# Rebuilding the start-up of an attention and FFN kernel: order of fills, loads and vector work

### Which function is being tuned?

```
xn = layernorm(x)                        # x: 16 x 2048 x 1024, no affine
q, k, v = xn@Wq, xn@Wk, xn@Wv            # 16 heads of 64
beta = sigmoid(xn@Wb + bb)               # 16 per token
q, k = l2norm(q), l2norm(k)              # per head
s = (q @ k^T) * beta[key token] * tril # no softmax
att = (s @ v) @ Wo
w = sign(weights)                        # >= 0 is +1, else -1
y = clip(xn @ w^T * scale + bias, -100, 100)
out = x + att + y
```

### What does the change do?

- Values and FFN of tiles 0 to 3 are filled in slices: values in groups of slices (0 to 3, 4 and 5, 6 and 7) for tiles 0, 1 and then 2, 3; the FFN's slices 0 to 2 the same way, then slices 3 to 7 over all four tiles. Keys are filled over tiles 0 to 2, queries over tiles 0 and 1.
- The beta logits of the four tiles come ahead of the FFN; VectorE adds their bias after its first sign.
- The beta weight is laid out by the host as 128 rows of 128 values in place of 1024 rows of 16, and loaded in one transfer of that shape.
- The FFN bias (512 KB) moves from the synchronous queue to GpSimd's, behind the FFN weights. x tiles 4 and 5 wait for Wk slice 3 instead of Wv slice 7.
- On ScalarE and VectorE the next tile's squares and head sums are put between those of a tile and its factor; the statistics of tiles 4 and 5 stand together behind the FFN additions; the four clips move behind the first masked scores.

```diff
--- before.py
+++ after.py
@@ -73,10 +73,8 @@
     add(("x", 3), 7, "x_turned", 4)
     for t in range(LEAD):
         first("v", "v_ev", t)
-    for t in range(2):
-        first("y", "y_ev", t)
     add(("b", 0), 7, "z_done", 1)
-    for t in range(2, LEAD):
+    for t in range(LEAD):
         first("y", "y_ev", t)
     for t in range(LEAD):
         first("k", "kh_done", t)
@@ -143,7 +141,7 @@
     wk_hbm = nc.dram_tensor("wk", [D, D], F32, kind="ExternalInput").ap()
     wv_hbm = nc.dram_tensor("wv", [D, D], F32, kind="ExternalInput").ap()
     wo_hbm = nc.dram_tensor("wo", [D, D], F32, kind="ExternalInput").ap()
-    wb_hbm = nc.dram_tensor("wb", [D, H], F32, kind="ExternalInput").ap()
+    wb_hbm = nc.dram_tensor("wb", [128, NT * H], F32, kind="ExternalInput").ap()
     bb_hbm = nc.dram_tensor("bb", [1, H], F32, kind="ExternalInput").ap()
     wfT_hbm = nc.dram_tensor("wfT", [D, D], F32, kind="ExternalInput").ap()
     fsc_hbm = nc.dram_tensor("fsc", [1, D], F32, kind="ExternalInput").ap()
@@ -284,11 +282,10 @@
                                    ident[:, :])
             ins.then_inc(bank_full, 1)
 
-        def slices(kind, W, tiles, there=None):
-
-            for di in range(NT):
-                if there is not None:
-                    there(di)
+        def slices(kind, W, tiles, d0, d1, there):
+
+            for di in range(d0, d1):
+                there(di)
                 for t in tiles:
                     for j in range(2):
                         key = (kind, t, j)
@@ -303,8 +300,6 @@
                             ins.then_inc(bank_full, 1)
 
         def value_slice(di):
-            if di >= 4 and di - 2 < LEAD:
-                turn_x(di - 2)
             pe.wait_ge(wv_landed[di], 16)
 
         def ffn_slice(di):
@@ -407,22 +402,23 @@
         pe.wait_ge(ident_done, 1)
         turn_x(0)
         turn_x(1)
-        slices("v", Wv, (0, 1), value_slice)
+        slices("v", Wv, (0, 1), 0, 4, value_slice)
+        turn_x(2)
+        turn_x(3)
+        slices("v", Wv, (2, 3), 0, 4, value_slice)
+        slices("v", Wv, (0, 1), 4, 6, value_slice)
+        slices("v", Wv, (2, 3), 4, 6, value_slice)
+        slices("v", Wv, (0, 1), 6, 8, value_slice)
+        slices("v", Wv, (2, 3), 6, 8, value_slice)
+        first_betas()
+        slices("y", Wf, (0, 1), 0, 3, ffn_slice)
+        slices("y", Wf, (2, 3), 0, 3, ffn_slice)
+        slices("y", Wf, (0, 1, 2, 3), 3, 8, ffn_slice)
+        slices("k", Wk, (0, 1, 2), 0, 8, key_slice)
+        project("k", Wk, 3, 0)
+        project("k", Wk, 3, 1)
+        slices("q", Wq, (0, 1), 0, 8, query_slice)
         for t in range(2, LEAD):
-            xnT_ready(t)
-            project("v", Wv, t, 0)
-            project("v", Wv, t, 1)
-        slices("y", Wf, (0, 1), ffn_slice)
-        first_betas()
-        for t in range(2, LEAD):
-            project("y", Wf, t, 0)
-            project("y", Wf, t, 1)
-        slices("k", Wk, (0,), key_slice)
-        for t in range(1, LEAD):
-            project("k", Wk, t, 0)
-            project("k", Wk, t, 1)
-        slices("q", Wq, (0,), query_slice)
-        for t in range(1, LEAD):
             project("q", Wq, t, 0)
             project("q", Wq, t, 1)
         t = LEAD
@@ -557,8 +553,8 @@
         act.wait_ge(const_done, 1)
         act.activation(lnv[:, 3:4], eps[:, :], AF.Ln)
         rstd_of(0)
+        xnT_evac(0)
         rstd_of(1)
-        xnT_evac(0)
         xnT_evac(1)
         rstd_of(2)
         rstd_of(3)
@@ -567,22 +563,30 @@
         for t in range(LEAD):
             v_evac(t, 0)
             v_evac(t, 1)
+        beta_of(0, 0, LEAD * H)
         rstd_of(LEAD)
         normalise(LEAD)
-        beta_of(0, 0, LEAD * H)
         rstd_of(LEAD + 1)
         normalise(LEAD + 1)
         n = 0
+        square(("k", 0, 0), n)
+        square(("k", 0, 1), n + 1)
         for t in range(LEAD):
-            square(("k", t, 0), n)
-            square(("k", t, 1), n + 1)
+            if t + 1 < LEAD:
+                square(("k", t + 1, 0), n + 2)
+            rk_of(t)
+            if t + 1 < LEAD:
+                square(("k", t + 1, 1), n + 3)
             n += 2
-            rk_of(t)
+        square(("q", 0, 0), n)
+        square(("q", 0, 1), n + 1)
         for t in range(LEAD):
-            square(("q", t, 0), n)
-            square(("q", t, 1), n + 1)
+            if t + 1 < LEAD:
+                square(("q", t + 1, 0), n + 2)
+            rq_of(t)
+            if t + 1 < LEAD:
+                square(("q", t + 1, 1), n + 3)
             n += 2
-            rq_of(t)
         t = LEAD
         beta_of(t, (t % LEAD) * H, (t % LEAD + 1) * H)
         square(("k", t, 0), n)
@@ -769,8 +773,8 @@
         v.tensor_scalar(ident[:, :], iota[:, :], 0.0, None, ALU.is_equal).then_inc(ident_done, 1)
         v.tensor_scalar(mask[:, :], iota[:, :], 0.0, None, ALU.is_ge)
         stats(0)
+        first_affine(0)
         stats(1)
-        first_affine(0)
         first_affine(1)
         stats(2)
         stats(3)
@@ -779,37 +783,39 @@
         v.wait_ge(scale_landed, 16)
         v.tensor_scalar(scale[:, :], scale[:, :], 2.0, None, ALU.mult).then_inc(doubled, 1)
         v.wait_ge(doubled, 1)
-        for i in range(NT):
+        sign(0)
+        first_logits()
+        for i in range(1, NT):
             sign(i)
-        stats(LEAD)
-        shift(LEAD)
         v.wait_ge(bias_landed, 16)
-        for t in range(2):
+        for t in range(LEAD):
             ffn(t, 0)
             ffn(t, 1)
-        first_logits()
-        clip(0)
-        clip(1)
-        stats(LEAD + 1)
-        shift(LEAD + 1)
-        for t in range(2, LEAD):
-            ffn(t, 0)
-            ffn(t, 1)
-            clip(t)
+        for t in (LEAD, LEAD + 1):
+            stats(t)
+            shift(t)
         n = 0
+        head_sums(ssk, 0, n, 0)
+        head_sums(ssk, 0, n + 1, 1)
         for t in range(LEAD):
-            head_sums(ssk, t, n, 0)
-            head_sums(ssk, t, n + 1, 1)
             n += 2
             guard(ssk, t, n, guard_k)
+            if t + 1 < LEAD:
+                head_sums(ssk, t + 1, n, 0)
             key_factor(t)
             keys(t)
+            if t + 1 < LEAD:
+                head_sums(ssk, t + 1, n + 1, 1)
+        head_sums(ssq, 0, n, 0)
+        head_sums(ssq, 0, n + 1, 1)
         for t in range(LEAD):
-            head_sums(ssq, t, n, 0)
-            head_sums(ssq, t, n + 1, 1)
             n += 2
             guard(ssq, t, n, guard_q)
+            if t + 1 < LEAD:
+                head_sums(ssq, t + 1, n, 0)
             queries(t)
+            if t + 1 < LEAD:
+                head_sums(ssq, t + 1, n + 1, 1)
         t = LEAD
         logits(t)
         head_sums(ssk, t, n, 0)
@@ -825,6 +831,8 @@
         guard(ssq, t, n, guard_q)
         queries(t)
         mask_scores(0)
+        for u in range(LEAD):
+            clip(u)
         stats(t + 2)
         shift(t + 2)
         ffn(t, 0)
@@ -899,8 +907,8 @@
                 pool.wait_ge(compared, i - OS + 1)
             pool.dma_start(slot(outt, i, OS), wfT_hbm[i * 128:(i + 1) * 128, :]).then_inc(wf_landed[i], 16)
             if i == 0:
-                pool.dma_start(Wb[:, :].rearrange("p (a c) -> p a c", c=H),
-                               wb_hbm.rearrange("(a p) c -> p a c", p=128)).then_inc(wb_landed, 16)
+                pool.dma_start(Wb[:, :], wb_hbm).then_inc(wb_landed, 16)
+        pool.dma_start(bias[:, :], fbi_hbm.broadcast_to([128, D])).then_inc(bias_landed, 16)
         for W, hbm, landed in ((Wk, wk_hbm, wk_landed), (Wq, wq_hbm, wq_landed)):
             for i in range(NT):
                 pool.dma_start(W[:, i * D:(i + 1) * D], hbm[i * 128:(i + 1) * 128, :]).then_inc(landed[i], 16)
@@ -948,9 +956,8 @@
         for t in range(LEAD):
             load(t)
         sp.dma_start(bb[:, :], bb_hbm.broadcast_to([128, H])).then_inc(bb_landed, 16)
-        sp.wait_ge(wv_landed[NT - 1], 16)
+        sp.wait_ge(wk_landed[3], 16)
         load(LEAD)
-        sp.dma_start(bias[:, :], fbi_hbm.broadcast_to([128, D])).then_inc(bias_landed, 16)
         load(LEAD + 1)
         turn_x(LEAD)
         for t in range(LEAD):
@@ -989,9 +996,15 @@
     return nc
 
 
+def beta_blocks(w):
+    return np.ascontiguousarray(w.reshape(NT, 128, H).transpose(1, 0, 2).reshape(128, NT * H))
+
+
 def host_layout(m):
 
+
     m = dict(m)
+    m["wb"] = beta_blocks(m["wb"])
     m["x"] = np.ascontiguousarray(m["x"].reshape(-1, D))
     m["wfT"] = np.ascontiguousarray(m.pop("wf").T)
     return m
@@ -1010,7 +1023,7 @@
         wk=np.ascontiguousarray(L0_attn_Wk, dtype=np.float32),
         wv=np.ascontiguousarray(L0_attn_Wv, dtype=np.float32),
         wo=np.ascontiguousarray(L0_attn_Wo, dtype=np.float32),
-        wb=np.ascontiguousarray(L0_attn_Wb, dtype=np.float32),
+        wb=beta_blocks(np.asarray(L0_attn_Wb, dtype=np.float32)),
         bb=np.ascontiguousarray(np.asarray(L0_attn_bb, dtype=np.float32).reshape(1, H)),
```

### What does the profiler show before the change?

The page is one execution under the profiler, slowest core; times in us unless marked ns, Lnnn a source line. Parts: engine busy times, 40 slices in busy tenths (PEclk is TensorE's granted clock), DMA queues, the critical chain, the costliest instruction groups (busy, mean ns, idle before and its releaser), DMA issues.

```text
span 673.6 us, 14353 instructions; the slowest of 8 cores (663.5 to 673.6 us)
## 1 busy us (share of the span) xinstructions
PE 634.6 (94%) x4832; PEld 310.8 (46%) x4832; DVE 438.0 (65%) x820; ACT 272.0 (40%) x629; POOL 52.9 (8%) x79
## 2 busy tenths in 40 slices
PE   3927997999999999999999999999999999999997
PEld 1303443545455445554454455545445554454553
DVE  6127776766666666676767666676676676766565
ACT  3301434435434454443444444434454443444430
POOL 6032020010000000000000000000000000000000
PEclk9958998999999999999999999999999999999999
DMA  9979979576765556757655666554655765555434
GB/s 196 227 204 160 122 114 208 133 108 125 179 114 154 107 128 127 138 108 126 124 113 116 141 126 127 128 119 98 129 124 128 137 129 111 119 102 95 106 83 110
DMA packets 118278, 88.26 MB, mean 131 GB/s; under 512 B 100544, under 2 KB 100544, under 8 KB 118208
## 3 DMA queue, kind: packets, MB, share of 16 engines
q1 hardware_dynamic: 106800, 58.22, 39.4%
q0 software_dynamic: 11408, 29.14, 26.0%
HBM read 55.12 MB, written 16.78 MB: 107 GB/s over the span
## 4 chain that ended last, share of the span: by engine, by line
PE 82%; DMA 7%; DVE 5%; ACT 2%; issue 2%; POOL 2%; ACTq 0%; DVEq 0%; SPq 0%; POOLq 0%
PE pB L340 56%; PE pB L352 16%; DMA outt<-wfT 6%; PE pB L387 3%; PE pB L367 3%; PE pB L394 2%; DVE ssq L685 1%; PE pS L403 1%; PE pB L299 1%; DVE qh L698 1%; DVE ssk L685 1%; PE pB L332 1%; ACT sq L520 1%; POOL Wv L895 1%; POOL outt L900 0%
## 5 line engine op out<-in xcount | busy, mean ns | idle before, releaser
L352 PE MATMUL pB<-Wo,ctxT 128*128 128x512 bf16 x512 | 115.7, 379 | 1.1 <-ACT ctxT L542 0.9
L340 PE MATMUL pB<-Wq,xnT 128*128 128x512 bf16 x488 | 114.7, 380 | 0.0
L340 PE MATMUL pB<-Wk,xnT 128*128 128x512 bf16 x488 | 110.3, 380 | 0.0
L340 PE MATMUL pB<-Wv,xnT 128*128 128x512 bf16 x472 | 108.3, 383 | 0.2 <-DVE kh L698 0.2
L340 PE MATMUL pB<-Wf,xnT 128*128 128x512 bf16 x472 | 106.7, 379 | 0.0
L520 ACT ACTIVATE sq<-pB 128x512 f32<-128x512 f32 x126 | 74.6, 597 | 59.1 <-PE pB L340 55.9
L731 DVE TENSOR_TENSOR sT<-pB,mask 128x512 bf16<-128x512 f32 x128 | 79.2, 681 | 0.8 <-PE pB L367 0.3
L352 PEld LDWEIGHTS pB<-Wo,ctxT 128*128 128x128 bf16 x512 | 49.8, 98 | 61.1 <-issue 1.7
L685 DVE TENSOR_REDUCE ssq<-sq 128x8 f32<-128x512 f32 x64 | 43.4, 684 | 46.7 <-ACT sq L520 46.7
L340 PEld LDWEIGHTS pB<-Wv,xnT 128*128 128x128 bf16 x472 | 46.5, 99 | 57.1 <-issue 2.6
L340 PEld LDWEIGHTS pB<-Wf,xnT 128*128 128x128 bf16 x472 | 45.7, 98 | 54.6
(11 more groups left out here) (84 smaller groups left out, 557.7 us busy)
## 6 DMA issues: line engine op xcount, KB each, us to landing
xf<-x SPq DMA_DIRECT2D x32, 512.0 KB, 4.3
outt<-x POOLq DMA_DIRECT2D x31, 512.0 KB, 6.3
out<-outt SPq DMA_DIRECT2D x31, 512.0 KB, 2.9
outt<-wfT POOLq DMA_DIRECT2D x8, 512.0 KB, 34.6
Wv<-wv POOLq DMA_DIRECT2D x8, 256.0 KB, 13.3
Wk<-wk POOLq DMA_DIRECT2D x8, 256.0 KB, 16.5
Wq<-wq POOLq DMA_DIRECT2D x8, 256.0 KB, 24.3
Wo<-wo POOLq DMA_DIRECT2D x8, 256.0 KB, 10.2
```

The costliest lines, as they stand in the source:

```text
L340: ins = pe.matmul(b, slot(xnT, t, XTS, di * 128, di * 128 + 128), W[:, di * D + j * 512:di * D + j * 512 + 512], start=(di == 0), stop=(di ...
L352: ins = pe.matmul(b, slot(ctxT, t, CS, p * 128, p * 128 + 128), Wo[:, p * D + j * 512:p * D + j * 512 + 512], start=(p == 0), stop=(p == P ...
```

### How long did it take before?

| what | value |
|---|---|
| time, median of 3 | 674.02 us (672.54 to 787.27) |
| profiled execution, its own time | 675.27 us |
| span of the profiled core (3), the slowest | 673.6 us |
| spans of the eight cores | 663.5 (core 2) to 673.6 us |
| first head sums of the keys, core 3 and core 2 | 71.83, 61.9 us |
| busy: TensorE, VectorE, ScalarE, GpSimd | 94%, 65%, 40%, 8% |
| TensorE busy, 30 to 40 us, 40 to 50 us, 50 to 60 us | 2.55, 4.16, 5.65 us |
| granted clock in these three (1.00 is full) | 0.78, 0.53, 0.83 |
| first Wk slice issued, median time to landing of the eight | 45.40 us, 16.5 us |
| chain of waits that ended last, up to 53.5 us | 41.3 us of it transfers of FFN weights |
| the same chain, 71 to 113 us | VectorE and ScalarE in turn |
| the same chain, from 112.92 us | TensorE |

### What was expected?

After the first 113 us TensorE was taken to bound the chain, so time won earlier moves the end equally. Gains of 7 + 3 - 1 make 9, a little more with slow core nearing quick ones: 12, hence 662 us, range 654 to 670.

### What happened to the run time?

Run time went up by 1.2%.

The changed kernel takes 680.44 us (median of 4 runs, 677.6 to 682.13) against 673.28 us before; the ratio is 1.0121, 95% interval 1.0082 to 1.0159. One of the four executions before (787.27 us) was in a slower state of the chip, and the ratio leaves it out; the median of the other three is 672.54 us. The change makes the kernel slower, by 7 us between the medians and 8 us by the ratio.

A forecast was written before the change was run, and what follows sets the result against it.

The forecast's parts named there:

- The keys begin near 51 us: Slow core's start: after the last sign one FFN slice of four tiles remains, 1.8 us; keys near 51, not 67.64.
- the 47 to 50 forecast: FFN fill on the slow core: the last sign comes at 47 to 50 us instead of 58.43.
- the x tiles stood in the FFN weights' way: FFN fill: beta weight's short rows cut to 128, two x tiles and bias (1.5 MB) put behind the starved FFN weights.
- The first squares come at 64 us on the slowest core against 71.13, a gain of 7 us: After three key tiles' fill, squares possible at 62; later Wk, x and bias transfers give part back: 64, 7 us won.
- the strongest way to slower: x tiles 4 and 5 land late, ScalarE's squares stand behind their normalisation: squares at 78, 680 us; slower 0.03.
- Some 3 us for eight tiles, from head sums put into the wait for Ln and Exp: VectorE's chain, 3.82 us a key tile: next tile's head sums in that wait save 0.4 us a tile.
- less 1 us for bank waits and clips: Query tiles 0 and 1 waiting for both key tiles' banks, and four clips (2.8 us) behind the first mask, cost about 1.

The follow-up runs named there:

- the repaired kernel: Changed kernel with copies for transposes, x tiles 4 and 5 waiting for the last Wv slice again, x tiles 6 and 7 loaded ahead of Wo: 668.35 us, ratio 0.9922.
- below its base: The kernel before with each of its 92 DMA transposes replaced by two plain copies, data left untransposed: 671.64 us, ratio 1.000.

### Why was the prediction wrong?

I forecast 662 us; it took 680.44, 7 to 8 us more than before. The main cause is the new gate on x tiles 4 and 5. They are loaded after the fourth Wk slice (54.8 us) and not after the last Wv slice (near 24), land at 63, and their statistics and normalisation, a chain of VectorE and ScalarE of 6 to 7 us that had been hidden behind the fills, now stand ahead of the first key squares on the path. With that one wait put back the time fell by 5.7 us, from 677.68 to 671.95, in kernels where plain copies replace the transposes and leave the data untransposed. (The two ran on different chips; relative to the kernel before on each chip the fall is 6.6 us.) The second cause is x tile 6, which reaches VectorE late. With x tiles 6 and 7 loaded ahead of the output weight Wo, the time fell by 3.1 us alone, and by 3.6 us on top of the gate. No repaired kernel was run with the transposes in place.

Point by point:

- **The keys begin near 51 us.** The time was nearly right, 52.8 us on the slowest core and 52.4 on average, but two errors cancelled in it. The last sign came at 46.6, earlier than the 47 to 50 forecast, and what remained of the FFN then took 6.2 us and not 1.8: TensorE was still more than three slices behind the signs. That the x tiles stood in the FFN weights' way was mostly wrong: with tiles 4 and 5 early again the signs were done 0.4 us later on average. For the signs the limit is then VectorE and not the loads: on core 4 it waits 4.5 us behind its first sign for TensorE's beta logits and then makes the other seven signs from 36.7 to 46.6 us without a wait. What brought the signs forward by 6 us, the beta weight in 128 rows, the bias moved or the order of fills, no run separates. The Trainium skill, page "DMA: Bandwidth & Descriptors", section "Specifications", gives 512 bytes as the least transfer for line rate; the old rows of the beta weight were 64 bytes of f32 and the new ones are 512. No run here shows what that was worth.
- **The first squares come at 64 us on the slowest core against 71.13, a gain of 7 us.** This is the step that failed, and it failed in two ways. The first is the path: the key banks were full near 64, but the squares started at 67.2 to 70.8 us, behind the normalisation of tile 5, and 5.1 us later than before on average. What was missing is the sum: the fourth Wk slice landed at 54.7, the load of x tile 4 took 8.4 us, and two tiles of statistics and normalisation take 6.9 through both engines, which gives 70 us, not 64. I had named this mechanism as the strongest way to slower and gave all slower outcomes 3%. That its time, 680 us, is the measured one is luck: it was worked out for squares at 78 us, and no core had them later than 70.8. The rest came from the late x tile 6.
- **The same step took its base from one core.** 71.13 is the latest of eight; the mean was 64.4. Of the 8.4 us by which the keys start earlier, 7.5 go back at once, because 48 matmuls fill three tiles before the first is full where 16 filled one. The forecast had this cost in it; against a base of 71.13 it still left a gain. Even in the repaired kernel the squares come only 1.6 us earlier on average (62.9 against 64.5), and it ends 3.3 us below its base (5.2 by the ratios), not 12.
- **Some 3 us for eight tiles, from head sums put into the wait for Ln and Exp, less 1 us for bank waits and clips.** The key tile did fall from 3.82 to 3.23 us. From the first squares to the first masked scores the mean stretch fell from 39.0 to 37.7 us in the repaired kernel, by 1.3 where 2 net were forecast. The first query tiles do wait for the banks of two key tiles: TensorE idled 2.4 us there on every core of the repaired kernel, and 5.67 and 2.15 us on the slowest core of the changed one.
- **The clips, part of that 1 us.** They cost nothing to speak of: with them in place and x tile 6 early, the stretch between the first two tiles' masked scores is 11.1 to 11.3 us, as short as the shortest of the kernel before (11.1). The x tile they stand beside I had not looked at. Its late landing took that stretch from 11.9 to 14.4 us on average, and on core 4 to 18.2.

Why x tile 6 came late is shown in part. Its load stands in the synchronous queue behind the transpose of query tile 3, and issuing that transpose, 1.2 us for most others, took 8.9 to 11.7 us on seven cores of the changed kernel and 5.2 on core 4, while the Wo loads were in flight; in the kernel before it took 5.9 to 9.9 us. On the seven cores x tile 6 then landed 5.6 to 7.7 us after its issue, on core 4 15.5. The Wo loads start when query tile 0 is transposed, and with the query chain shortened that is 12.8 us ahead of the first masked scores on average where it was 14.8. This fits the later landing, but no run isolates it.

What stays open is why x tiles 6 and 7 took 15.5 and 16.1 us to land on core 4 alone (5.6 to 9.9 on the others). Tile 6 was issued 4.3 us after the last Wo load on that core. The Trainium skill, page "DMA: Bandwidth & Descriptors", section "Issuing engines are not separate DMA queues", says that transfers started by any engine run on the same 16 DMA engines and interleave. The runs agree in that x tile 6, moved ahead of Wo, had landed long before it was wanted; they don't show that Wo alone was to blame for the 15.5 us.

### What carries over to other kernels?

When a load is postponed to make way for others, follow its data through every engine to the first work that stands behind it in program order, and price that as a chain of both engines with their waits, not as busy time; moving the block elsewhere in the order gains nothing unless something hides it (moved behind the keys, with the loads still late, it left the time at 677.43 us against 677.68). Take the base of a gain from the mean of the cores as well as from the slowest, since a stall that only one core has is not there to be won on the others. And where a fill is widened to more tiles, the first result comes later by the tiles added: 8 us of earlier start became 1 to 2. Before calling a load late, look at what stands ahead of it in its queue too: x tile 6 waited for the issue of a transpose before its own transfer began.

### What did the runs show of the hardware?

- A DMA issue can hold its queue for long. In the changed kernel the transpose of query tile 3, issued while the eight Wo loads were being issued or in flight, took 5.2 to 11.7 us to issue on the eight cores, and 5.9 to 9.9 us in the kernel before, where most others took 1.2 to 1.3. The loads of x tiles 6 and 7 stand behind it in the queue. On core 4 the transpose of key tile 4, right behind those loads, took 9.09 us more.

On core 0, then on core 4:

```profile
99.38 11.16 SPq L949 DMA_TRANSPOSE qT<-qh  x1
110.63 1.01 SPq L927 DMA_DIRECT2D xf<-x  x2
...
99.58 5.19 SPq L949 DMA_TRANSPOSE qT<-qh  x1
104.86 1.35 SPq L927 DMA_DIRECT2D xf<-x  x2
106.30 9.09 SPq L942 DMA_TRANSPOSE kT<-kh  x1
```

- 1 MB of x ahead of 4 MB of FFN weights moved the last sign by only 0.4 us (45.8 to 46.1, means of eight cores on two chips). The fill was by then held by the engines: on core 4 of the changed kernel VectorE waited 0.9 us in all for FFN slices, and 4.5 us for TensorE's beta logits.
- 92 transposes on the DMA engines replaced by copies of the same bytes in 256-byte pieces left the whole time of the kernel before as it was (ratio 1.000, 0.997 to 1.003).
